# Causal attention with its query chunks in descending order, fewer maxima two units ahead, and a five-slot query operand

### Which function is being tuned?

```python
scores = jnp.einsum('bhsd,bhtd->bhst', q, k) / scale
causal = jnp.tril(jnp.ones((S, S), dtype=bool))
scores = jnp.where(causal[None, None], scores, -jnp.inf)
attn = jax.nn.softmax(scores.astype(jnp.float32), axis=-1).astype(x.dtype)
out = jnp.einsum('bhst,bhtd->bhsd', attn, v)
...
x = x + _L0_attn_ref(_layernorm(x, axis=-1), L0_attn_w_qkv, L0_attn_w_out)
x = x + _L0_ffn_ref(...)
x = x + _L1_attn_ref(...)      # the same core without the causal mask
x = x + _L1_ffn_ref(...)
```

### Which lines change?

In the causal layer the units run with chunk 3 first and chunk 0 last; in the second layer the order stays. `ahead` becomes 3/8 of a unit's reductions in both layers (it was 6/8 in the causal one), and 4 for unit 1. `Q` has five slots instead of three; the first five units' operands are loaded during the projection, each when its chunk's queries have been stored. The three small instructions that finish a unit's maxima are issued at the latest ahead of the point where TensorE turns them. In the normalization one semaphore takes over another's part.

```diff
+Q_RING = 5
...
-            dve.tensor_scalar(k.ve[:, :], k.mv[:, :, 1], EPS, None, ALU.add).then_inc(var_ready, 1)
+            dve.tensor_scalar(k.ve[:, :], k.mv[:, :, 1], EPS, None, ALU.add).then_inc(stats_step, 1)
...
+def unit_order(layer):
+
+    chunks = range(C) if layer else range(C - 1, -1, -1)
+    return [(c, g) for c in chunks for g in range(G)]
...
-    c, g = divmod(n, G)
+    c, g = unit_order(layer)[n]
...
-                if c == 0:
-                    sp.wait_ge(q_stored, 16)
+                mine = [n for n in range(Q_RING) if unit_order(layer)[n][0] == c]
+                if mine:
+                    sp.wait_ge(q_stored, 16 * (c + 1))
                     sp.wait_ge(q_cleared, 1)
-                    for n in range(3):
+                    for n in mine:
                         load_queries(sp, k, layer, n)
...
-    units = [(c, g) for c in range(C) for g in range(G)]
+    units = unit_order(layer)
...
-    ahead = [len(reductions(n)) * (6 if causal else 3) // 8 for n in range(NU)]
+    ahead = [len(reductions(n)) * 3 // 8 if n != 1 else 4 for n in range(NU)]
...
-            for n in range(3, NU):
-                sp.wait_ge(q_cleared, n - 2)
+            for n in range(Q_RING, NU):
+                sp.wait_ge(q_cleared, n - Q_RING + 1)
                 load_queries(sp, k, layer, n)
...
+                cleared = sum(1 for m in range(1, n) if m + Q_RING - 1 < NU)
+                if cleared:
+                    pool.wait_ge(q_cleared, cleared)
...
             def clear_queries(n):
-                m = n - 3
+                m = n - Q_RING
                 pool.wait_ge(e_done, e_number["scores", m, *halves[m][-1], 1] + 1)
-                pool.memset(k.Q[:, n % 3, :, :].bitcast(F32), 0.0).then_inc(q_cleared, 1)
+                pool.memset(k.Q[:, n % Q_RING, :, :].bitcast(F32), 0.0).then_inc(q_cleared, 1)
...
-                    if h == 1 and n >= 1 and n + 2 < NU:
-                        clear_queries(n + 2)
+                    if h == 1 and n >= 1 and n + Q_RING - 1 < NU:
+                        clear_queries(n + Q_RING - 1)
...
-                dve.tensor_copy(k.outT(n), acc).then_inc(acc_free, 1)
+                dve.tensor_copy(k.outT(units[n][0] * G + units[n][1]), acc).then_inc(acc_free, 1)
...
                 todo = last_reductions(n + 2) + first_reductions(n + 3)
+                before_shift = sum(len(slot) for slot in plan(n + 1)[:shift_at[n + 1]]) if -1 <= n < NU - 1 else len(todo)
                 for i in range(len(todo) + 1):
                     if n >= 0 and i == acc_after:
                         take_acc(n)
                     if i >= urgent and follow:
                         follow.pop(0)()
+                    while i >= before_shift and follow:
+                        follow.pop(0)()
...
-        k.Q = sb("Q", [P, 3, 2, CW], F32R)
+        k.Q = sb("Q", [P, Q_RING, 2, CW], F32R)
```

More of the change, by code:

```diff
@@ L63, in norm_phase @@
         x_loaded, stats_step = [sem(f"x_loaded{c}") for c in range(C if first else 0)], sem("stats_step")
-        var_ready, std_ready, xn_ready = sem("var_ready"), sem("std_ready"), sem("xn_ready")
+        std_ready, xn_ready = sem("std_ready"), sem("xn_ready")
         turned, xnT_ready = sem("turned"), sem("xnT_ready")
@@ L119, in _ @@
                 dve.sem_inc(stats_step, 2)
-            dve.tensor_scalar(k.ve[:, :], k.mv[:, :, 1], EPS, None, ALU.add).then_inc(var_ready, 1)
+            dve.tensor_scalar(k.ve[:, :], k.mv[:, :, 1], EPS, None, ALU.add).then_inc(stats_step, 1)
             dve.wait_ge(std_ready, 1)
             dve.reciprocal(k.rstd[:, :], k.std[:, :]).then_inc(stats_step, 1)
-            dve.wait_ge(stats_step, 3)
+            dve.wait_ge(stats_step, 4)
             for t in range(T):
@@ L129, in _ @@
         def _(act):
-            act.wait_ge(var_ready, 1)
+            act.wait_ge(stats_step, 3)
             act.activation(k.std[:, :], k.ve[:, :], ACT.Sqrt).then_inc(std_ready, 1)
@@ L157, in load_queries @@
             heads = k.q_rows[product // 2].rearrange("(h d) s -> d h s", d=HD)
-            sp.dma_start(k.Q[rows, n % 3, :, :].bitcast(F32), heads[:, HG * g + half:HG * (g + 1):2, c * CW:(c + 1) * CW]
-                         ).then_inc(k.q_loaded[n % 3], 16)
+            sp.dma_start(k.Q[rows, n % Q_RING, :, :].bitcast(F32), heads[:, HG * g + half:HG * (g + 1):2, c * CW:(c + 1) * CW]
+                         ).then_inc(k.q_loaded[n % Q_RING], 16)
 def project_phase(nc, k, layer):
@@ L467, in score_maxima @@
                 if i == 0:
-                    pe.wait_ge(k.q_loaded[n % 3], 16 * QUERY_COPIES * (n // 3 + 1 + layer * len(range(n % 3, NU, 3))))
+                    pe.wait_ge(k.q_loaded[n % Q_RING], 16 * QUERY_COPIES * (n // Q_RING + 1 + layer * len(range(n % Q_RING, NU, Q_RING))))
                 if m >= 2:
@@ L474, in score_maxima @@
                         out = mpair(m)[:, half, q * w:(q + 1) * w]
-                        mm = pe.matmul(out, k.Q[rows, n % 3, b, t * P:(t + 1) * P],
+                        mm = pe.matmul(out, k.Q[rows, n % Q_RING, b, t * P:(t + 1) * P],
                                        k.K[rows, 2 * g + b, a * CW:a * CW + w], start=True, stop=True)
@@ L501, in scores @@
                         mm = pe.matmul(ebank(e)[:, at:at + CW - low], k.K[rows, 2 * g + block, kt * P:(kt + 1) * P],
-                                       k.Q[rows, n % 3, block, low:CW], start=True, stop=True)
+                                       k.Q[rows, n % Q_RING, block, low:CW], start=True, stop=True)
                         if piece == len(jobs[x]) - 1:
@@ L559, in spread_shift @@
                     pool.wait_ge(masked, masks_done(n - 1, halves[n - 1][shift_at[n - 1]][0]))
+                cleared = sum(1 for m in range(1, n) if m + Q_RING - 1 < NU)
+                if cleared:
+                    pool.wait_ge(q_cleared, cleared)
                 for half in (0, 1):
-                    pool.tensor_copy(k.Q[shift_rows(half), n % 3, 1, :], k.Q[shift_rows(half), n % 3, 0, :]
+                    pool.tensor_copy(k.Q[shift_rows(half), n % Q_RING, 1, :], k.Q[shift_rows(half), n % Q_RING, 0, :]
                                      ).then_inc(spread_done, 1)
@@ L598, in take_shift @@
                 for half in (0, 1):
-                    copy = act.activation(k.Q[shift_rows(half), n % 3, 0, :], ebank(e)[shift_rows(half), :], ACT.Copy)
+                    copy = act.activation(k.Q[shift_rows(half), n % Q_RING, 0, :], ebank(e)[shift_rows(half), :], ACT.Copy)
                 copy.then_inc(e_done, 1)
@@ L1221, in build @@
         k.y_rows = nc.dram_tensor("y_rows", (2, S, D), F32, kind="Internal").ap()
-        k.q_loaded = [sem(f"q_loaded{slot}") for slot in range(3)]
+        k.q_loaded = [sem(f"q_loaded{slot}") for slot in range(Q_RING)]
         k.weights_loaded, k.tables_loaded = sem("weights_loaded"), sem("tables_loaded")
```

### Where does the old version spend its time?

How to read it: one execution, slowest core, us unless ns; L and a number is a source line. 1 busy time by engine, 2 the same in 40 slices (tenths; PEclk the granted TensorE clock), 3 DMA queues, 4 the chain that set the end, 5 groups by cost and what they waited for, 6 DMA issues and landing times. The chain is left out here.

```text
span 1667.4 us, 30716 instructions
## 1 busy us (share of the span) xinstructions
PE 1471.0 (88%) x11729; PEld 657.5 (39%) x11729; DVE 1165.0 (70%) x1556; ACT 1045.8 (63%) x1992; POOL 226.3 (14%) x314
## 2 busy tenths in 40 slices
PE   6768889999998999786799999999999999984774
PEld 3433343343334444332233333333333333343774
DVE  6756799999714011247999999999999998336223
ACT  2434568768885322223188888888888888861552
POOL 4122121211110000021000000000000000000674
PEclk9567899999999999965599999999999999995898
DMA  4200000000000000020000000000000000003455
GB/s 167 79 13 14 14 14 8 8 13 8 2 1 1 1 0 0 9 95 26 0 4 10 9 8 8 8 8 8 8 8 8 8 8 1 1 2 124 114 142 144
DMA packets 34286, 45.91 MB, mean 28 GB/s; under 512 B 6001, under 2 KB 18750, under 8 KB 33632
## 3 DMA queue, kind: packets, MB, share of 16 engines
q1 hardware_dynamic: 29535, 38.76, 7.7%
q0 software_dynamic: 2496, 4.21, 0.8%
q10 hardware_dynamic: 2112, 1.05, 0.2%
HBM read 36.06 MB, written 8.85 MB: 27 GB/s over the span
## 5 line engine op out<-in xcount | busy, mean ns | idle before, releaser
L628 DVE TENSOR_REDUCE maxp<-banks 128x2 f32<-128x1024 f32 (+3 forms) x800 | 941.7, 1199 | 121.1 <-PE banks L475 61.8
L611 ACT ACTIVATE probs<-banks 128x512 f32<-128x512 f32 x1568 | 842.3, 596 | 219.9 <-PE banks L501 172.8
L520 PE MATMUL banks<-probs,V 128*9 128x256 f32 (+3 forms) x6016 | 488.0, 399 | 3.7 <-POOL probs L575 3.0
L501 PE MATMUL banks<-Q,K 64*128 64x512 f32 (+3 forms) x1664 | 436.5, 485 | 8.1 <-ACT probs L611 4.7
L475 PE MATMUL banks<-K,Q 64*128 64x512 f32 (+3 forms) x1664 | 379.7, 437 | 61.1 <-DVE maxp L628 35.2
L501 PEld LDWEIGHTS banks<-Q,K 64*128 64x128 f32 x1664 | 181.0, 188 | 364.9 <-ACT probs L611 299.0
L475 PEld LDWEIGHTS banks<-K,Q 64*128 64x128 f32 x1664 | 181.3, 200 | 107.5 <-DVE maxp L628 73.6
L520 PEld LDWEIGHTS banks<-probs,V 128*9 128x9 f32 x6016 | 91.2, 88 | 252.7 <-ACT probs L611 194.8
L561 POOL CAST Q<-Q 32x512 fp32r<-32x512 f32 x64 | 38.8, 607 | 671.1 <-ACT Q L599 669.1
L808 PE MATMUL banks<-work,flex 128*128 128x512 f32 x256 | 110.5, 592 | 0.0
L575 POOL TENSOR_SCALAR_AFFINE_SELECT probs<-probs 128x256 f32<-128x256 f32 (+1 forms) x112 | 47.6, 439 | 363.7 <-ACT probs L611 363.0
(11 more groups left out here) (157 smaller groups left out, 918.8 us busy)
## 6 DMA issues: line engine op xcount, KB each, us to landing
ew<-in_down SPq DMA_DIRECT2D x39, 256.0 KB, 2.8
Q<-q_rows SPq DMA_DIRECT2D x256, 32.0 KB
tables<-in_tables SPq DMA_DIRECT2D x2, 2048.0 KB, 8.9
q_rows<-qb SPq DMA_DIRECT2D x8, 512.0 KB, 2.8
up_all<-in_up SPq DMA_DIRECT2D x1, 2064.0 KB, 12.3
flex<-in_h SPq DMA_DIRECT2D x2, 1024.0 KB, 7.9
x<-in_x SPq DMA_DIRECT2D x4, 256.0 KB, 3.9
xn_rows<-xn SPq DMA_DIRECT2D x1, 1024.0 KB, 6.8
```

Source lines behind the costliest of these rows:

```text
L501: mm = pe.matmul(ebank(e)[:, at:at + CW - low], k.K[rows, 2 * g + block, kt * P:(kt + 1) * P], k.Q[rows, n % 3, block, low:CW], start=True ...
L520: mm = pe.matmul(acc[32 * j:32 * j + HD + 1, low + a:low + z], k.V9[:, kt, g * HG + j, :], k.probs[:, tile, at + a:at + z], start=(s == 0) ...
L611: act.activation(k.probs[:, number % 8, :], ebank(e), ACT.Exp, scale=scale).then_inc(e_done, 1)
L628: dve.tensor_reduce(dst, src, AX.X, ALU.max).then_inc(m_done, 1)
```

### What were the times without the change?

| | |
|---|---|
| time, median of 3 | 1668.86 us (1667.9 to 1669.16) |
| profiled execution | 1669.09 us, span 1667.4 us |
| PE busy | 1471.0 us (88%) |
| DVE busy | 1165.0 us (70%) |
| ACT busy | 1045.8 us (63%) |
| POOL busy | 226.3 us (14%) |
| L628, reductions | x800, 941.7 us busy |
| L611, exponentials | x1568, 842.3 us busy |

### What happened to the run time?

New time over old: 0.9837, so faster.

The changed kernel takes 1641.61 us (median of 4, 1640.22 to 1642.34) against 1669.01 us: ratio 0.9837, 95% interval 0.9822 to 0.9852, 27.4 us less. The forecast time was 1641 us.

The account below looks back on a forecast made before the run. Causal attention was taken as bound by VectorE's reductions in the opening, then mainly ScalarE's exponentials: 98 + 46 + 112 + 111 + 72 + 48 = 487 us against 518, 31 us less. Forecast 1641 us, range 1624 to 1662.

Parts of the forecast that it names:

- The change turns that round: Causal attention: rising order makes VectorE run ahead and leaves exponentials alone at the end; reversing it gives 31 us less.
- Short units owed their 22 us to loads: Chunk 0's causal units, about 22 us apart: five slots take the wait for loads out; no separate size given.
- The rival that the prediction named: Short units at the end stay at 22 us by latency chain; layer about 554, kernel about 1704 us; slower 0.06.
- the sum: Causal layer's end: 98 + 46 + 112 + 111 + 72 + 48 = 487 us against 518, 31 us less.
- Chunk 3's operand in time: Opening of causal attention, from 53 us: chunk 3's operand should have landed, since keys are built until 52 us.
- The second layer: Eight reductions leave the opening, about 10 us less, and lengthen the first unit about 9 us: no gain beyond 1 us.

### Why the time was right and its reason was not

**The main cause.** Attention runs in 16 units, four for each chunk of 512 queries, and with the causal mask those of chunk 0 have least to do. The kernel before lost its time in the units of chunks 0 and 1 to one stall. The query operand of unit n + 2 goes into the slot of unit n - 1, which is cleared and loaded only when unit n is running (5.4 us from the clearing to the first use), and TensorE, told to compute the scores for 6/8 of unit n + 2's row maxima during unit n, stood still behind that load: 21.9 us over the causal layer, with the exponentials of unit n waiting too and the granted clock at 0.65 in the short units. With the slots put to five and neither the order nor the maxima ahead changed, the kernel took 1642.9 us against 1667.9, no such wait was left, and just the five units that had waited were shorter, by 27.8 us together. With four slots it took 1643.6. With fewer maxima ahead alone (3/8, three slots, rising order) it took 1642.6, with 15.5 us of the wait gone. Any one of these gives 24 to 25 of the 27.4 us that the change gains (intervals of 5 to 6 us to either side), and of the changed kernel's parts either can be put back: with three slots it took 1641.4 us, with 6/8 ahead 1643.7.

**"The change turns that round": the step that failed.** The prediction put the 31 us that it expected in causal attention down to the order, because VectorE works ahead for larger units when they rise and the end is exponentials alone. The order alone gave 4.8 us (1663.1); 16.9 us of the wait were still in it, 5 us less than before and so about as much less as it gained. With everything but the order the kernel took 1633.6 us, about 7 us less than the changed one's 1640.2 to 1641.6. Where the time goes is seen in the stretches, in us, that the chunks took in the profiles (the first number runs to the start of the first exponential, each other to the chunk's last sum):

| | to the first exponential | chunk 0 | chunk 1 | chunk 2 | chunk 3 | end |
|---|---|---|---|---|---|---|
| before | 66.9 | 83.0 | 95.2 | 126.7 | 146.3 | 518.1 |
| five slots alone | 68.2 | 63.0 | 86.7 | 126.9 | 147.3 | 492.2 |
| five slots, 3/8 ahead, rising | 66.6 | 63.3 | 84.8 | 125.5 | 146.9 | 487.2 |
| changed (chunk 3 first) | 97.1 | 42.4 | 74.9 | 114.1 | 162.7 | 491.2 |

The falling order does shorten chunks 0, 1 and 2, by 42 us against the rising kernel with the same slots and maxima ahead. But it pays 30.5 us in the opening, where ScalarE waits until 94.6 us for the first shift, and 15.8 us in chunk 3: nothing is left.

**Short units owed their 22 us to loads: right, and given too small a place.** The prediction said that five slots take the wait for loads out of the short units, and gave it no number. It was nearly the whole gain. The row of it, 18.1 us of waits for the query operand between 82 and 150 us, stood in the trace of the kernel before; an interval of 22 us for 10 exponentials of 0.6 us should have led there first. The rival that the prediction named (short units slow by their chain of steps, 1704 us) did not come: at the end of the layer they took 13.3, 13.8, 9.7 and 5.6 us, where the sum had 12 for each.

**The sum itself: its number was in part luck.** It was made from durations and so held whatever moved them. First exponentials were forecast at 98 us and came at 97.1; first unit 46 us, measured 48.7; chunk 3's others 112 and 114.1; chunk 2 111 and 114.1; chunk 1 72 and 74.9; chunk 0 48 and 42.4. The first unit and the three stretches behind it were together 10.8 us longer than forecast, chunk 0 was 5.6 us shorter, and the layer ended at 491.2 us, not 487. The sum's 31 us from 1669 would give 1638, yet the forecast said 1641; the 3 us between have no term. They nearly cover the 4 us by which the sum fell short.

**Chunk 3's operand in time: right for the data, wrong for the issue.** The loads had landed, but their 32 issues took 10.85 us and held the end of the projection back, and VectorE stood idle for 2.93 us. With three of the four units' loads issued later that idle time was 0.47 us, and the kernel took 1632.9 us. Only those 2.5 us are shown to come from the loads. The profiled run, 1624.4 us, was the fastest of six, and in it the first two short units ended together 5.8 us sooner at a granted 1.00, against 0.74 and 0.75 in the changed kernel's profile; what made the median lower by 7 to 9 us stays open.

**The second layer: right.** The prediction had about 10 us less in the opening, for eight reductions fewer, about 9 us more in the first unit, and no gain beyond 1 us. From its first reduction to its first shift the layer took 40.9 us, before 50.0: 9.1 us less. The first unit then took 53.4 us instead of 46.5: 6.9 more. The 2.2 us that this gains don't show in the total, because the way from causal attention's last sum to the first reduction was 262.9 us and before 260.7; it varied between 259.1 and 262.9 us from kernel to kernel. Another 2.2 us fell away late in the layer, in one interval that was 43.6 us before (clock 0.92 in it) and 41.4 us after (1.00). It was 42.4 us in the changed kernel's other profile, so I don't count it as shown.

### What carries over to other kernels?

When a long change is made of several parts, cures of the same stall don't add: here more slots, fewer maxima ahead and the new order alone gave 25.0, 25.3 and 4.8 us, and together 27.4. The best pair, slots and fewer maxima ahead without the new order, gave about 36 us (1633.6 against 1669.5), so try the parts one by one and in pairs. Look first for units that take far longer than the work in them, and for the one wait, in the engine's own order, that everything behind must sit through. A ring of buffers is deep enough when clearing, issue and landing fit between the end of the slot's last use and the first instruction that wants it again; use the data later or add one slot, whichever is cheaper, before work is put into a new order. And in a phase that waits for its issues at the end, put there only those loads that its successor needs at once.

### What did the runs show that I had not expected?

- The best two of the kernels lie near each other: rising order with five slots and 3/8 ahead 1633.6 us, descending with late loads 1632.9 us; their intervals (0.9761 to 0.9822, 0.9759 to 0.9826) are nearly the same. The two together were not run.
- The granted clock in the same short units with the same matmuls was 0.74 in one profile and 1.00 in another, 13.3 and 10.5 us for one unit. The late-loads kernel ranged over 1624.4 to 1640.0 us in six runs; the clock of the short units is a likely part of that, but only one of those runs has a profile.
- Repeating the matmuls of the short units' maxima won nothing: 1637.0 and 1637.9 us against 1632.9 and 1633.6 without. In the rising kernel the clock over one unit was 1.00 with the repeats and 0.75 without; in the falling one it had been 1.00 without them too.
- Eight issues of 32 KB take 2.69 us of SyncE, 0.34 us each; 32 take 10.85 us.
